# A state-space scan with expert routing beside it: ScalarE makes the routing probabilities, and the three-part split of B and C stays in PSUM

### Which function is being tuned?

```python
def attn(x, ...):                          # 8 sequences, 371 frames each, 256 inner channels, 16 states
    xc = silu(conv(x_in))
    dbc = einsum('bli,ei->ble', xc, x_proj_w)
    delta, B_mat, C_mat = dbc[..., :1], dbc[..., 1:17], dbc[..., 17:]
    delta = softplus(delta @ dt_w.T + dt_b)          # the step
    dA = exp(delta[..., None] * A)
    h = scan(dA, (delta * xc)[..., None] * B_mat[:, :, None, :])
    y = einsum('blis,bls->bli', h, C_mat)
    ...
def ffn(x, ...):
    probs = softmax(x @ router_w + router_b)         # 64 experts
    top_w, top_idx = top_k(probs, 42)
    top_w = softmax(top_w)                           # a second exponential, of the probabilities
    ...
```

### Which lines change?

On the routing side, VectorE no longer multiplies the exponentials by the negative reciprocal of their sum; ScalarE does it with three copies that carry a scale per partition, just ahead of its second exponential. VectorE keeps a memset of the sentinel columns, a negation and a reciprocal of three columns. On the split side, the remainder after the high part is written back into `pre` instead of an SBUF tile, the middle and the low part are made from there in slots 3 and 4 (they were in 6 and 14), the remainder itself is made in slot 2 (it was in 3), and the two step projections, which overwrite `pre`, come behind the low part (slots 3 and 5 for 1 and 3). In the opening, ScalarE makes the middle part ahead of the gate's silu.

```diff
-            "dbc": 0, "b_c_high": 0, "b_c_rest": 3, "dt0": 1, "dt_abs0": 4, "dt1": 3, "dt_abs1": 7, "b_c_mid": 6,
-            "b_c_low": 14, ...
+            "dbc": 0, "b_c_high": 0, "b_c_rest": 2, "dt0": 3, "dt_abs0": 6, "dt1": 5, "dt_abs1": 8, "b_c_mid": 3,
+            "b_c_low": 4, ...
@@ dt_tensor, dt0
-                        pe.wait_ge(ev["rest_ready"], done(b))
+                        pe.wait_ge(ev["bc_ready"], done(b))
@@ dt_scalar, b_c_mid
-                act.copy(bc[q][64:128, :], rest[64:128, :]).then_inc(ev["bc_mid_ready"], 1)
+                act.copy(bc[q][64:128, :], pre[64:128, 0:T]).then_inc(ev["bc_mid_ready"], 1)
@@ dt_vector
-                dve.tensor_tensor(rest[:], pre[:, 0:T], bc[q][:], ALU.subtract).then_inc(ev["rest_ready"], 1)
+                dve.tensor_tensor(pre[:, 0:T], pre[:, 0:T], bc[q][:], ALU.subtract).then_inc(ev["rest_ready"], 1)
...
-                dve.tensor_tensor(bc[q][96:128, :], rest[96:128, :], bc[q][96:128, :], ALU.subtract
+                dve.tensor_tensor(bc[q][96:128, :], pre[96:128, 0:T], bc[q][96:128, :], ALU.subtract
                                   ).then_inc(ev["bc_ready"], 1)
@@ post_scalar, exp_again
+                act.wait_ge(ev["srec_ready"], done(b))
+                for i in range(3):
+                    last = act.activation(qn[:, i, 0:EXPERTS], ex[:, i, :], ACT.Copy, scale=srec[:, i:i + 1])
+                last.then_inc(ev["qn_ready"], 1)
                 act.wait_ge(ev["qn_ready"], done(b))
@@ post_vector, probs
-                dve.reciprocal(wrec[:], ssum[:]).then_inc(ev["srec_ready"], 1)
-                dve.wait_ge(ev["srec_ready"], done(b))
-                dve.scalar_tensor_tensor(out=srec[:], in0=wrec[:], scalar=-2.0, in1=wrec[:], op0=ALU.mult, op1=ALU.add
-                                         ).then_inc(ev["nsrec_ready"], 1)
+                dve.memset(qn[:, :, EXPERTS:QCOLS], 1.0)
+                dve.tensor_scalar(wrec[:], ssum[:], -1.0, None, ALU.mult).then_inc(ev["nsrec_ready"], 1)
                 dve.wait_ge(ev["nsrec_ready"], done(b))
-
-                dve.tensor_tensor(qn[:, :, 0:EXPERTS], ex[:], over_experts(srec[:]), ALU.mult)
-                dve.memset(qn[:, :, EXPERTS:QCOLS], 1.0).then_inc(ev["qn_ready"], 1)
+                dve.reciprocal(srec[:], wrec[:]).then_inc(ev["srec_ready"], 1)
@@ opening of ScalarE
             dt_scalar(act, 0, "b_c_high")
+            dt_scalar(act, 0, "b_c_mid")
             first_silu_z(act, 0)
             act.preload_act_table_set("natural_log_exp_and_others")
             dt_scalar(act, 0, "dt_abs0")
-            dt_scalar(act, 0, "b_c_mid")
```

More of the change, by code:

```diff
@@ L243, in whole @@
         raw = sb("raw", [P, 2 * HALVES, T])
-        rest = sb("rest", [P, T])
         dt_pos, dt_abs, dt_rec, dt_q0 = (
@@ L355, in whole @@
             "dtrec_ready", "dts2_ready", "dtsq_ready", "dtquad_ready", "dA_ready", "sq2_ready", "sq3_ready", "xhi_ready", "ex_ready",
-            "ew_ready", "cw_hi_ready", "comb_ready", "bc_hi_ready", "bc_mid_ready",
+            "qn_ready", "ew_ready", "cw_hi_ready", "comb_ready", "bc_hi_ready", "bc_mid_ready",
             *(f"{n}{i}" for n in ("r0_steps", "r0_squared", "step_ready") for i in (1, 2, 3)))}
@@ L360, in whole @@
             "y_ready2", "cen2_ready", "h_ready", "cen3_ready", "xn3_ready",
-            "top_ready", "srec_ready", "nsrec_ready", "qn_ready",
+            "top_ready", "srec_ready", "nsrec_ready",
             "low_found", "low_dropped", "wm_ready", "wsum_ready", "wrec_ready", "bc_ready", "cw_big_ready",
@@ L422, in whole @@
         WHEN = {
-            "dbc": 0, "b_c_high": 0, "b_c_rest": 3, "dt0": 1, "dt_abs0": 4, "dt1": 3, "dt_abs1": 7, "b_c_mid": 6,
-            "b_c_low": 14, "dt_exp": 8, "dt_rec": 8, "dt_s": 9, "dt_squares": 15, "series1": 17, "series2": 21, "delta": 25,
+            "dbc": 0, "b_c_high": 0, "b_c_rest": 2, "dt0": 3, "dt_abs0": 6, "dt1": 5, "dt_abs1": 8, "b_c_mid": 3,
+            "b_c_low": 4, "dt_exp": 8, "dt_rec": 8, "dt_s": 9, "dt_squares": 15, "series1": 17, "series2": 21, "delta": 25,
             "dx": 27, "mean1": 7, "center1": 10, "sq1": 10, "var1": 12, "rsqrt1_scalar": 14, "rsqrt1_vector": 18, "newton1": 15,
```

### Where does the old version spend its time?

The page is one execution under the profiler, slowest core; times in us unless marked ns, Lnnn a source line. Parts: engine busy times, 40 slices in busy tenths (PEclk is TensorE's granted clock), DMA queues, the critical chain, the costliest instruction groups (busy, mean ns, idle before and its releaser), DMA issues.

```text
span 1549.3 us, 21811 instructions
## 1 busy us (share of the span) xinstructions
PE 1444.4 (93%) x6451; PEld 728.4 (47%) x6451; DVE 1111.5 (72%) x1220; ACT 1225.9 (79%) x1873; POOL 985.0 (64%) x566
## 2 busy tenths in 40 slices
PE   8788898889877888999999999999999999999997
PEld 5444545545544543444444444444444444444443
DVE  1497999998999967899998555555555555555553
ACT  2787787787774588888888888888888888888885
POOL 1077887787797665766676556655566556656664
PEclk9889999999999999999999999999999999999999
DMA  3022222222132100111110000000000000000000
GB/s 92 21 58 65 50 69 69 51 70 67 50 74 68 39 28 15 41 53 44 55 53 17 8 7 1 0 1 8 1 0 1 7 0 0 0 1 8 0 0 7
DMA packets 39571, 46.34 MB, mean 30 GB/s; under 512 B 5836, under 2 KB 37310, under 8 KB 39486
## 3 DMA queue, kind: packets, MB, share of 16 engines
q1 hardware_dynamic: 39486, 45.30, 11.0%
HBM read 43.57 MB, written 1.71 MB: 29 GB/s over the span
## 4 chain that ended last, share of the span: by engine, by line
PE 50%; POOL 24%; issue 17%; DVE 5%; ACT 3%; DMA 1%; POOLq 0%; SPq 0%; DVEq 0%; ACTq 0%
POOL m_lo L1293 12%; PE ysum L1117 7%; PE ysum L1118 7%; PE ysum L1119 7%; PE pair L1108 7%; PE pair L1110 7%; PE pair L1109 7%; POOL hc L776 7%; PE pair L1503 2%; DVE hs L764 1%; POOL rs L417 1%; POOL dt_q L601 1%; PE ysum L680 1%; POOL yb L637 1%; PE post L787 1%
## 5 line engine op out<-in xcount | busy, mean ns | idle before, releaser
L1293 POOL TENSOR_TENSOR m_lo<-m,m_hi 128x990 f16<-128x990 f32 x288 | 620.6, 2156 | 368.9 <-ACT m_hi L1206 368.0
L1200 ACT ACTIVATE m<-pair,b_T 128x495 f32<-128x495 f32 x768 | 488.6, 674 | 120.3 <-PE pair L1110 119.5
L1206 ACT CAST m_hi<-m 128x990 f16<-128x990 f32 x384 | 387.8, 1010 | 22.2 <-DVE m L1287 21.5
L1287 DVE TENSOR_TENSOR m<-m,pre 128x990 f32<-128x990 f32 x216 | 255.0, 1184 | 175.6 <-ACT m L1200 164.3
L1287 DVE TENSOR_TENSOR m<-m,post 128x990 f32<-128x990 f32 x168 | 198.7, 1185 | 148.7 <-ACT m L1200 148.5
L1117 PE MATMUL ysum<-m_hi,w_all 128*128 128x495 f16 x768 | 287.6, 375 | 9.8 <-POOL m_lo L1293 6.7
L1108 PE MATMUL pair<-x_hi,w_all 128*128 128x495 f16 (+1 forms) x768 | 286.9, 374 | 2.1 <-DVE yb L872 1.4
L1119 PE MATMUL ysum<-m_hi,w_all 128*128 128x495 f16 x768 | 286.9, 374 | 0.0
L1109 PE MATMUL pair<-x_lo,w_all 128*128 128x495 f16 (+1 forms) x768 | 286.7, 373 | 0.0
L1110 PE MATMUL pair<-x_hi,w_all 128*128 128x495 f16 (+1 forms) x768 | 286.6, 373 | 0.0
L1118 PE MATMUL ysum<-m_lo,w_all 128*128 128x495 f16 x768 | 286.5, 373 | 0.0
(11 more groups left out here) (266 smaller groups left out, 1365.8 us busy)
## 6 DMA issues: line engine op xcount, KB each, us to landing
cs<-c_rows SPq DMA_DIRECT2D x128, 185.5 KB, 3.0
stage<-in_L_ffn_w_dram SPq DMA_DIRECT2D x32, 512.0 KB, 3.9
out_dram<-o_rows SPq DMA_DIRECT2D x6, 192.0 KB
rows<-in_x_dram SPq DMA_DIRECT2D x1, 704.0 KB, 8.4
rows<-in_x_dram SPq DMA_DIRECT2D x1, 512.0 KB, 6.7
wrow<-in_L_tok_W_dram SPq DMA_DIRECT2D x1, 320.0 KB, 2.8
out_dram<-o_rows SPq DMA_DIRECT2D x5, 55.5 KB
rows<-in_x_dram SPq DMA_DIRECT2D x1, 256.0 KB, 3.5
```

Of the source, the lines that this page charges most:

```text
L1200: act.activation(m[j % BUFS][:, h, :], up_bank[j % 2][h][:, 0:WIDE], ACT.Gelu, scale=1 / (XSCALE * WSCALE), bias=b1_T[:, bass.ds(BLOCKS * ...
L1206: act.copy(m_hi[j % BUFS][:], m[j % BUFS][:]).then_inc(hi_ready, 1)
L1287: dve.tensor_tensor(m[j % BUFS][:], m[j % BUFS][:], bank[:, 0:WIDE].unsqueeze(1).broadcast_to([P, HALVES, WIDE]), ALU.mult).then_inc(m_rea ...
L1293: eng.tensor_tensor(m_lo[j % BUFS][:], m[j % BUFS][:], m_hi[j % BUFS][:], ALU.subtract).then_inc(lo_ready[LO_ON[j]], 1)
```

### How fast was the old version?

| what | value |
|---|---|
| time, median of 3 | 1549.68 us |
| profiled execution: its own time, span | 1551.22 us, 1549.3 us |
| busy over the span: PE, DVE, ACT, POOL | 93%, 72%, 79%, 64% |
| of 336 us of the scan stage (110 to 446): PE, DVE, ACT, POOL busy | 295.47, 307.35, 260.87, 267.27 us |
| VectorE's longest waits in the stage (110 to 460) | logits 8.3 us in 5, dx 6.1 us once, state sums 5.0 us in 6 |
| one scan, one product with B (VectorE) | 1696 ns, 920 ns |
| one product with C (GpSimd) | 1658 ns |
| before the first scan, ScalarE: cast to the middle part, table load | 0.50 us, 1.28 us |

### What was predicted before the run?

VectorE was taken to pace the scan stage (307.35 of 336 us busy). Savings of 7.9 us (routing) and 6.9 us (low part), 14.8 us, less 1.0 and 2 us, left 11.8 us net: 1538 us, range 1528 to 1545.

### Did it help?

The edit hardly moved the run time (+0.3%).

The changed kernel takes 1554.62 us (median of 11 runs, 1552.57 to 1560.3), against 1550.23 us for the kernel before (median of 11, 1548.73 to 1552.0). The ratio is 1.003 with a 95% interval of 1.0020 to 1.0039: slower by some 4.4 us, outside the forecast range and on the other side of no change. The profiled execution took 1554.41 us, with a span of 1552.5 us (before: 1549.3).

A forecast was written before the change was run, and what follows sets the result against it.

The forecast's parts named there:

- its own saving: Low part of the split on VectorE: a PSUM operand saves 0.98 us in each of 7 sequences, 6.9 us in all.
- The three-column negation: VectorE's routing work: expected to wait for GpSimd like its predecessor, the three-column operation of 898 ns.
- the routing part: Sequence ends: removing VectorE's 1.87 us product keeps about 1.0 us at 6 boundaries and 1.87 us at the last, 7.9 us.
- The last one: End of the last sequence: VectorE keeps the whole 1.87 us of the removed probability product.
- The give-back of 2 us: Scan stage: longer waits for the logits take back 2 us of the 14.8 us saved.
- a cap on what the routing part saves: Sequence boundaries: the remainder in slot 2 waits for ScalarE, which carries 0.9 us more, so VectorE keeps about 1.0 us.
- The rival of the forecast: Scan-stage waits take all VectorE saves; the opening's 1 us and 0.5 us at 7 first drops remain: 1554 us; slower, 0.05.
- The opening: Before the first scan: the middle part (0.50 us) and its wait come ahead of the step, costing 1.0 us.

### Why was the prediction wrong?

**What was right.** VectorE paces the scan stage, and its side operations with two SBUF inputs stall beside GpSimd: with a PSUM operand the low part of the split (VectorE's subtraction that makes the third bf16 part of B and C) took 553 ns in place of 1504, so its own saving was 0.95 us each time, where 0.98 was forecast. That they wait for GpSimd holds: in the kernel before, all seven probability products of the scan stage ended 0.21 or 0.22 us after the GpSimd operation beside them (not with it, as the forecast read: 240.84 against 240.62 us). The three-column negation still stalled, 751 ns on average. For moving the probability product to ScalarE (the routing part) the forecast was 7.9 us; with that part alone the kernel took 1540.42 us against 1551.14, a gain of 10.7 us (0.7%, interval 0.53% to 0.87%). The trace shows 1.2 to 1.5 us of the 1.87 us kept at each of six ends of a sequence, where 1.0 was forecast, 8.0 us in all. The last one, for which 1.87 us were counted, is off the path: the last scan starts 12.4 us earlier, but the span is only 10.3 us shorter, and in the kernel before TensorE begins the experts at 523.04 us, before that scan ends (523.68). So that the 8.0 us of the trace come so close to the 7.9 us of the forecast is in part luck. Two further stretches of 2.5 and 1.1 us, in which only the kernel before was slow, more than make up the rest of that trace's difference; the granted clock of the stretches of 56 us around them was 0.91 and 0.94 there and 1.00 and 0.97 in the faster trace.

**The main cause: the other half of the change, the early split with the projection behind it, costs more than the routing part gains.** This half makes the remainder, the middle and the low part of B and C in slots 2, 3 and 4 of a sequence's 32 (3, 6 and 14 before) and runs the projection of the step behind them. Put alone into the kernel before, it took 1568.31 us against 1551.14, 17.2 us slower (interval 0.85% to 1.25%). On top of the routing part it costs 14.2 us (1554.62 - 1540.42). The forecast counted 6.9 us of gain for this half, and 1 us of cost ahead of the first scan.

**The step that failed.** It was to price the split by what the low part's operation saves, 0.98 us in each of 7 sequences, and the places to which it, the remainder and the projection moved by almost nothing. Two things were wrong in it.

First, the saving is more than given back. Against the kernel with the routing part alone, VectorE won 9.2 us at the low part's old place over six sequences, less the 3.3 us that the shorter operation takes at its new place: 5.9 us, as forecast. It lost 8.45 us again over the last seven states of the same sequences. There it waits 4.3 us longer for the logits (12.7 against 8.4) and 3.5 us for the decays of three scans, which the routing part alone does not have. The profile names no releaser for these three ("issue"), but each scan starts 0.09 us after ScalarE has made its decays; in the changed kernel:

```profile
341.81 1.08 ACT L715 ACTIVATE dA<-delta,a_neg 128x370 f32<-128x370 f32 x2
...
342.98 1.70 DVE L763 TENSOR_TENSOR_SCAN hs<-dA,pair 128x742 f32<-128x742 f32 x1 [1.18 <-issue]
```

A kernel with the routing part alone that left the whole low part out, without moving anything, won 8.5 us at that place, lost 4.4 us behind it, and came out 5.3 us faster (1535.16 against 1540.42 us). So the 6.9 us that the forecast counted for making this operation shorter are not to be had at its old place even by leaving it out: its stall was in part free there, since VectorE then waits for the logits, which come through ScalarE, GpSimd and TensorE. The give-back of 2 us that the forecast allowed, for logits alone, was the right kind and four times too small; waits for decays it did not have.

That the late projection makes the give-back larger is argued from three traces and not shown by a run of its own. With the three parts made early in SBUF and the projection at its old place, 5.2 us were lost over those seven states and no scan waited over 0.6 us for its decays. The waits of ScalarE, 110 to 460 us, fit that. In the kernel before:

```profile
ACT dt_pos L550 <- PE pre L498: 4.3, 3, 1.9
```

and in the changed one:

```profile
ACT dt_pos L549 <- PE pre L497: 13.9, 12, 2.3
```

ScalarE stands 9.6 us longer in front of the step's projection (1.0 us in all with the routing part alone, 9.7 us with only the projection moved), and what follows in its list comes later. In a sequence of the changed kernel the exponential and logarithm of the step end just before the square of the centred output, which starts 1.2 us after its input is there, where in the kernel before it had started at once (0.03 us). Timeline of the changed kernel:

```profile
382.35 0.92 ACT L558 ACTIVATE dt_rec<-dt_abs,two 128x742 f32<-128x742 f32 x1
383.30 0.82 ACT L560 ACTIVATE dt_rec<-dt_rec 128x742 f32<-128x742 f32 x1
384.02 0.81 ACT L820 ACTIVATE sq<-cen 128x742 f32<-128x742 f32 x1
```

(The centred output had been ready at 382.80 us.)

Second, the new places cost time of their own. Each move, put alone on the routing part (1540.42 us), was slower: the remainder one slot earlier 1544.26 us, remainder, middle and low part early 1552.57 us, the projection two slots later 1548.21 us. In the early slots VectorE arrives before ScalarE has made the high part, and waits 10.6 us for it in place of 1.4. The forecast had that wait, but only as a cap on what the routing part saves, 0.9 us each time; in the first two sequences, where no routing stands ahead of the remainder, VectorE waited over 3 us each time. With the remainder put back to its old slot the changed kernel took 1551.54 us, so that wait accounts for some 3 us of the loss. It is no fixed price: moved to slot 2 in the kernel before, the remainder waited 5.7 us longer and the time did not grow (1549.67 us), since VectorE then waited 4.5 us less for the state sums. The late projection puts off the mean of the gated output, which follows it on TensorE: with only the projection moved VectorE waited 6.0 us for that mean, in the changed kernel 2.8 us, in the kernel with the routing part alone 0.2 us. (With the three parts made early and the projection at its old place it waited 3.2 us for it, in three sequences with the clock at its lower level just before.)

How the 14 us divide between the early parts and the late projection is not settled to better than some 3 us: the intervals are of that size, with the projection alone moved the times fall into two groups some 5 us apart, and the stalls beside GpSimd change with the time at which an operation comes. With only the projection moved the low part, still in SBUF, took 1870 ns on average in place of 1504. No run gives the low part its PSUM operand without the late projection.

**The rival of the forecast.** It gave 1554 us, and that time came, but by another way, so its figure was luck: it had the waits eat up all that VectorE saves, and on top of that the opening's 1 us and 0.5 us at each first drop (VectorE's first step of the top-k, which waits for the second exponential). Put in alone, the routing part kept its saving, and the drops waited 1.7 us in 7, half of what the rival had.

**The opening** lost 0.63 us, where 1.0 was forecast. **The clock** is not the cause of the changed kernel's loss: over six stretches of 56 us from 110 us on, the granted clock averaged 0.97 in it and 0.96 before. With the routing part alone it was higher, 0.985, but two sequences of the changed kernel that ran at 1.00 throughout (307.2 to 424.3 us) took 58.8 and 58.3 us all the same, against 56.1 and 56.5 us with the routing part alone. In the split alone and with only the projection moved the lower level goes with the longest waits: from 388 to 396 us of the former the clock was 0.50, and VectorE waited 3.8 us for the mean.

### What carries over to other kernels?

A stall on the pacing engine is worth what the wait behind it does not take up: take it out alone first (leave the work out if need be) and see what the next wait becomes. When engines work through lists in order, the place of an operation is a price of its own, for the engine that arrives early and for all that stands behind it, and one that buys a cheaper operand with a longer hold of a PSUM bank moves every later user of the bank. Two changes in one diff are to be measured apart: here one gained 0.7% and the other, by itself, lost about 1%.

### What did the runs show of the hardware?

The stall beside GpSimd does not go by size. The negation of three columns took 158 to 1133 ns in the changed kernel, by when it came; the reciprocal of three columns behind it always 175 to 177 ns, and the memset 63 ns in every one of eight. The low part with one PSUM operand took 552 to 554 ns in all eight sequences of the changed kernel; with two SBUF inputs 545 to 1777 ns in the kernel before, and up to 2023 ns with the late projection.

The Trainium skill, in "SBUF — State Buffer", section "Who interferes with whom", says that a VectorE instruction with two SBUF inputs contends with a GpSimd instruction that reads SBUF, and one with at most one such input, outside the two-port modes, does not. The low part's 553 ns against 1504 agree with it. The negation has one SBUF input and stalled all the same; the page counts tensor_scalar, which it is, among the operations that can enter those modes, and whether it did so here no run shows.

That the length of a stall hangs on the slots of other operations was not expected: the same low part took 1387, 1504 and 1870 ns on average in three kernels that differ only in slots, and between the last two its own slot is the same. The timelines show why: the stalled operation ends a fixed time after the GpSimd operation that ran when it started. In four traces (the kernel before, the routing part alone, and that with only the projection moved or only the split made early) all 27 low parts that met one ended 0.40 to 0.42 us after it. The product of the kernel before ended 0.21 or 0.22 us after it in all seven cases, the negation of the changed kernel 0.02 or 0.03 us in all six. So the stall is what is left of GpSimd's operation. Of the same sequence, the low part that started 0.59 us into a GpSimd operation of 1.63 us took 1.44 us, and the one that started 0.01 us into it took 2.02 us; one that started in a gap of GpSimd's took 0.55 us.
